# Releasing the even tiles' scores once the next chunk's keys are made

## The edit

The set that releases the even tiles' scores is filled one step after product 4 of the next chunk is in the order, and no longer after product 7. In the rounds of `alternate` the first even `s` step thus stands in the round of product 5, where it stood in that of `qkv.end`: three rounds earlier. Everything that follows it in the stream (`ext`, `lg.out`, `lt`) and what waits for `ext` (the second half of `sel`, `pv`) moves with it. No instruction is added or dropped; the waits on semaphores are worded as before, while the turns of the six shared PSUM banks, which are counted along the order, and the total weight by which a front is dealt out follow the new order.

```diff
@@ order_of_steps
     IDLE = ("idle",)
-    have_kv, have_logits, have_x1 = set(), set(), set()
+    have_k, have_logits, have_x1 = set(), set(), set()
...
         for n in range(8):
             yield ("qkv", b, c, n)
-        have_kv.add((b, c))
+            if n == 4:
+
+                have_k.add((b, c))
         yield ("qkv.end", b, c)
 
     def scores(b, c):
         for par in (ODD, EVEN):
-            while par == EVEN and c + 1 < NCH and (b, c + 1) not in have_kv:
+            while par == EVEN and c + 1 < NCH and (b, c + 1) not in have_k:
                 yield IDLE
             for hp in range(2):
                 yield ("s", b, c, par, hp)
...
-    sets = (have_kv, have_logits, have_x1)
+    sets = (have_k, have_logits, have_x1)
```

## The program it belongs to

```python
qkv = jnp.einsum('oc,bchw->bohw', w_qkv, x)
q, k_, v = jnp.split(qkv, 3, axis=1)
q_flat = q.reshape(B, h, d, L)
k_patch = _extract_patches(k_, KSIZE, PAD).reshape(B, h, d, k2, L)
v_patch = _extract_patches(v, KSIZE, PAD).reshape(B, h, d, k2, L)
logits = jnp.einsum('bhdl,bhdkl->bhkl', q_flat, k_patch)
attn = jax.nn.softmax(logits, axis=2)
attn_out = jnp.einsum('bhkl,bhdkl->bhdl', attn, v_patch).reshape(B, C, H, W)
...
out = alpha * conv_out + beta * attn_out
x = x + jnp.einsum('oc,bchw->bohw', w_proj, out)
...
x = x + _L1_conv_ref(_gn(x), L1_conv_w_off, L1_conv_b_off, L1_conv_w)
```

## The kernel as it stood

| | |
|---|---|
| time, median of 3 runs | 5120.31 us (5120.28 to 5121.21) |
| the profiled execution's own time | 5117.95 us |
| its span | 5116.1 us |
| TensorE matmul (PE) busy | 4809.1 us, 94% |
| VectorE (DVE) busy | 4390.4 us, 86% |
| ScalarE (ACT) busy | 2264.7 us, 44% |
| GpSimd (POOL) busy | 2266.5 us, 44% |
| mean granted TensorE clock | 0.985 of full |

### Its profile

One profiled execution on the slowest core, in us unless ns is written; L12 is line 12 of the kernel. 1 busy time (PEld: TensorE's weight loads), 2 busy tenths in 40 slices (PEclk: granted clock), 3 DMA queues, 4 the chain that ended last, 5 costly groups with the idle time before them and its releaser, 6 DMA issues. The chain is left out here.

```text
span 5116.1 us, 79746 instructions
## 1 busy us (share of the span) xinstructions
PE 4809.1 (94%) x26576; PEld 2621.2 (51%) x26576; DVE 4390.4 (86%) x11210; ACT 2264.7 (44%) x5368; POOL 2266.5 (44%) x2311
## 2 busy tenths in 40 slices
PE   7889999999999999999999999999999999998888
PEld 4545554455545555455554555545554555544343
DVE  5758898888988889888888888898888988989998
ACT  2244444344443444534444344444444344444554
POOL 0004444444444444444444444444444444445776
PEclk9989999999999999999999999999999999999999
DMA  5447888888788788878889788897887978889998
GB/s 170 149 132 255 275 276 303 307 271 281 275 322 286 270 287 276 329 273 277 279 286 333 255 283 277 283 335 255 290 280 275 334 266 274 275 306 345 388 397 349
DMA packets 495153, 1455.13 MB, mean 284 GB/s; under 512 B 47636, under 2 KB 117660, under 8 KB 494492
## 3 DMA queue, kind: packets, MB, share of 16 engines
q0 software_dynamic: 331776, 1208.11, 67.3%
q1 hardware_dynamic: 162972, 241.94, 13.3%
HBM read 1313.27 MB, written 136.59 MB: 283 GB/s over the span
## 5 line engine op out<-in xcount | busy, mean ns | idle before, releaser
L784 POOL DMA_INDIRECT G<-table,IDX x2304 | 2265.6, 983 | 2810.4 <-DVE V L1443 2075.8
L803 PE MATMUL ps<-VT,s_wconv 128*128 128x512 f32 x4608 | 2256.1, 613 | 61.6 <-DVE R L1227 61.1
L1443 DVE SCALAR_TENSOR_TENSOR V<-G,WT,V 128x256 f32<-128x256 f32 x4608 | 2019.0, 479 | 123.3 <-DVE V L1443 4.1
L1169 ACT ACTIVATE VT<-ps 128x512 f32<-128x512 f32 x1152 | 686.2, 596 | 2272.8 <-PE ps L1010 2271.3
L803 PEld LDWEIGHTS ps<-VT,s_wconv 128*128 128x128 f32 x4608 | 817.9, 192 | 862.6 <-issue 823.7
L1436 DVE SCALAR_TENSOR_TENSOR V<-G,WT 128x256 f32<-128x256 f32 x2304 | 1007.4, 478 | 129.0 <-ACT G L1158 83.7
L1010 PEld LDWEIGHTS ps<-s_ident,V 128*128 128x128 f32 x4608 | 571.1, 143 | 746.5 <-issue 743.2
L1158 ACT ACTIVATE G<-G,WT 128x256 f32<-128x256 f32 x1844 | 837.6, 499 | 108.1 <-DMA G<-table,IDX 106.9
L1189 DVE TENSOR_TENSOR E<-ps,s_band 128x512 f32<-128x512 f32 x1024 | 649.2, 681 | 238.5 <-PE ps L865 162.1
L1010 PE MATMUL ps<-s_ident,V 128*128 128x128 f32 x4608 | 705.1, 276 | 81.6 <-DVE V L1443 80.0
L841 PE MATMUL ps<-XN,s_wqk 128*128 128x512 f32 x1024 | 489.3, 605 | 19.4 <-ACT XN L1071 19.4
(11 more groups left out here) (102 smaller groups left out, 2650.4 us busy)
## 6 DMA issues: line engine op xcount, KB each, us to landing
table<-E SPq DMA_DIRECT2D x256, 256.0 KB, 6.7
G<-table,IDX POOLq DMA_INDIRECT x2304
X<-in_x SPq DMA_DIRECT2D x64, 512.0 KB, 8.5
x<-X SPq DMA_DIRECT2D x64, 512.0 KB, 6.8
R<-x SPq DMA_DIRECT2D x64, 512.0 KB
out<-R SPq DMA_DIRECT2D x64, 512.0 KB, 6.6
G<-in_x SPq DMA_DIRECT2D x56, 512.0 KB, 4.0
XN<-in_x SPq DMA_DIRECT2D x7, 512.0 KB, 10.3
```

The source lines that it names most:

```text
L784: e.indirect_dma_start(G[a % NG][:, :], None, T[b % 2], bass.IndirectOffsetOnAxis(ap=IDX[:, col:col + 1], axis=0)).then_inc(d_g[a % NG], 16)
L803: mm = e.matmul(CV[oh][:, :], s_wconv[:, h, t, oh * P:(oh + 1) * P], VT[U % 2][:, h, :], start=(t == 0 and h == 0), stop=(t == 8 and h == 1))
L1169: e.activation(VT[U % 2][:, :, 2 * P * pair:2 * P * (pair + 1)], BK[banks.place[use]][:, :].rearrange("p (h n) -> p h n", h=2), ACT.Copy). ...
L1443: e.scalar_tensor_tensor(vt[:, :], gt[:, q * C:(q + 1) * C], WT[:, col, q:q + 1], vt[:, :], ALU.mult, ALU.add).then_inc(lerp[q - 1], 1)
```

## Forecast, written ahead of the run

No work is removed, so only TensorE's idle time can be filled: its waits bound image 0's front, and later it is 9 tenths busy beside a nearly full VectorE. 5120 - 10 - 3 + 2 = 5109 us, range 5095 to 5123.

## Timing with the edit

Slower: a run takes 2.6% more time than it did.

| | before | after |
|---|---|---|
| median of 8 runs | 5120.45 us (5119.58 to 5121.36) | 5253.18 us (5247.73 to 5256.74) |
| span of the profiled execution | 5116.1 us | 5247.2 us |
| span until the first interpolation (image 0's front) | 403.4 us | 413.7 us |
| convolutions of images 0 to 6, pairs 0 to 95 and 120 to 143 | 3560.4 us | 3640.4 us |
| the same, pairs 96 to 119 | 739.9 us | 779.8 us |

The ratio is 1.0258, 95% interval 1.0247 to 1.0269: 133 us slower. A pair is one `lerp` step, two gathered tiles of 128 pixels; an image has 144. The rows by pair are cut from the trace at the first instruction of each `lerp`, and the half-clock row adds up the stretches of the span in which the granted clock was 0.5, that is 1.2 GHz.

What follows compares the result with a forecast made beforehand.

Steps and rivals of the forecast that it cites:

- The wait ahead of the extraction can be filled with value products: Before the logits' extraction (L880), TensorE's 2.10 us idle per chunk: two value products of 1.25 us each recover 1.4 us of it.
- 10 us to be won in image 0's front: Image 0's front, running alone: 1.4 us recovered ahead of the extraction in each of seven chunks, 10 us.
- VectorE's order costs 2 us: Later fronts: masks standing closer together in VectorE's order hold up interpolations, losing 2 us of 3 us recovered there.
- adverse case: Seven fronts beside a convolution: bunched masks cost TensorE 0.3 us in each of 56 chunks, 17 us; 5127 us, no own chance.
- The waits for interpolated pixels and the residual are not touched: TensorE's later waits, beside a nearly full VectorE: 80.0 and 61.1 us, which the change does not touch.

## Review

### Why the prediction was wrong

The forecast was 5109 us, with a chance of one half for a gain of over 0.2%; the kernel took 5253.18 us, 133 us more than before. Two causes were found, of like size, in runs that change one of them as nearly as the kernel allows. The order is that of the steps; the dealing is where in the convolution of the image before each step of a front falls:

| | dealing of before | dealing of after |
|---|---|---|
| order of before | 5120 us | 5169 us |
| order of after | 5172 us | 5253 us |
| even scores early, extraction at its old place | 5181 us | not run |

**Main cause, first half: the new order makes VectorE wait where TensorE is behind.** With the dealing as before, the order costs 51 us, or 61 where only the even scores come early and the extraction is held back by three idle rounds. VectorE takes its instructions in order. The even scores' first masks now stand directly behind value products 4 and 5, ahead of the projection's addition, its statistics and a pair's interpolation. In a stretch of image 2's convolution after the change (timeline: start and length in us; lines from 122 on stand two further down than in the kernel before):

```profile
1869.88 1.88 PE L948 MATMUL ps<-ACX,s_wproj 128*128 128x512 f32 x4
...
1871.51 1.86 DVE L1445 SCALAR_TENSOR_TENSOR V<-G,WT,V 128x256 f32<-128x256 f32 x4
...
1876.89 1.15 PE L846 MATMUL ps<-s_wv,XN 128*128 128x292 f32 x4
...
1877.97 1.20 PE L867 MATMUL ps<-QB,KP 64*128 64x192 f32 x12
...
1879.20 1.29 DVE L1191 TENSOR_TENSOR E<-ps,s_band 128x512 f32<-128x512 f32 x2 [5.83 <-PE ps L867]
...
1882.97 0.68 DVE L1221 TENSOR_TENSOR X<-ps,X 128x512 f32<-128x512 f32 x1
...
1883.71 1.20 PE L867 MATMUL ps<-QB,KP 64*128 64x192 f32 x12 [0.67 <-DVE X L1221]
...
1886.18 0.41 PE L916 MATMUL ps<-ACX,s_selp 32*128 32x176 bf16 x6 [1.28 <-DVE E L1191]
```

VectorE has run ahead and idles 5.83 us, until TensorE has worked off product 4, a contraction, a transpose, product 5 and the scores. Then TensorE waits for it in turn: 0.67 us for the bank of the projection, whose product had ended at 1871.76 and whose addition stood behind the mask, and 1.28 us for a bank of the weights. The same place before the change:

```profile
1829.94 0.68 DVE L1219 TENSOR_TENSOR X<-ps,X 128x512 f32<-128x512 f32 x1
...
1830.55 1.27 DVE L1344 BATCH_NORM_STATS2 st<-X 128x6 f32<-128x512 f32 x2
...
1831.74 0.86 DVE L1436 SCALAR_TENSOR_TENSOR V<-G,WT 128x256 f32<-128x256 f32 x2
```

There the addition, the statistics and an interpolation filled that time. With only VectorE's own list changed, so that these go first and the first even masks come just ahead of the next masks, the kernel took 5208.6 instead of 5253.18 us; with the extraction held back as well, 5135.98 instead of 5181.22 us. Both are 45 us. What is left in the latter case, 15 us, is for TensorE's earlier scores and the second even masks, and was not split. The Trainium skill says the same of the queue (PSUM — Partial Sum Buffer, Engine vs sequencer instructions: "ScalarE/VectorE/GpSimdE queues are strict FIFO"), and the trace agrees: this ready addition stood behind a mask that waited 5.83 us.

**Main cause, second half: the dealing.** The front of an image is dealt out by weight over the 144 pairs of gathered tiles of the convolution before it, and idle steps weigh too. The change drops 36 of them per image, so a front's total weight falls from 2868 to 2724, and most of it is dealt to other pairs of the convolution. The old order with the new dealing took 5169.18 us, 49 us more than before. The new order with the total weight restored, so that all from a front's last chunk on is dealt as before and most of what stands ahead of it too, took 5171.95, 81 us less than the change. Half of those 81 us, 40, sit where no even score stands: pairs 96 to 119 took 779.8 us over seven images after the change, 739.9 before and 739.6 with the tail dealt as before. The steps of the front there are the same in the same order. One of these stretches, of image 2, before and after (window; busy us and count of PE, PEld, DVE, ACT, POOL; granted clock, DMA share, GB/s):

```profile
2036.20:2142.00 105.80, 102.34 (x542) 52.57 (x541) 88.11 (x256) 53.91 (x118) 47.97 (x50) 1.00 0.89 320
```

```profile
2097.10:2209.20 112.10, 102.01 (x521) 52.40 (x518) 85.04 (x254) 51.89 (x113) 44.61 (x47) 0.95 0.83 293
```

It is 6.3 us longer. Matmuls are busy for as long as before, 21 fewer of them at a clock of 0.95 where it had been 1.00; TensorE's idle time grew by 6.6 us, from 3.5 to 10.1. Its waits in the stretch, before and after:

```profile
PE ps L962 <- ACT KP L1122: 1.8, 1, 1.8
PE ps L914 <- DVE E L1189: 1.4, 1, 1.4
PE ps L914 <- ACT VT L1169: 0.3, 1, 0.3
```

```profile
PE ps L964 <- ACT KP L1124: 4.0, 1, 4.0
PE ps L916 <- DVE E L1191: 3.1, 1, 3.1
PE ps L843 <- ACT XN L1073: 2.9, 1, 2.9
```

The same three waits of 4.0, 3.1 and 2.9 us stand in these pairs in images 0 to 5 after the change, and in the old order with the new dealing. With the tail dealt as before they are back at 1.8, 1.4 (1.9 in one image) and nothing. So it is these waits that the dealing makes there. Why the first two grew is not shown; the last of them can be read from the trace. After the change:

```profile
2114.40 1.51 ACT L1073 ACTIVATE XN<-XN,gn 128x512 f32<-128x512 f32 x2
...
2115.96 2.49 PE L843 MATMUL ps<-XN,s_wqk 128*128 128x512 f32 x4 [2.95 <-ACT XN L1073]
2118.24 3.11 PE L948 MATMUL ps<-ACX,s_wproj 128*128 128x512 f32 x4
...
2121.39 0.69 DVE L1221 TENSOR_TENSOR X<-ps,X 128x512 f32<-128x512 f32 x1 [4.37 <-PE ps L948]
```

The normalised input and the first query product of the next front now fall into the same half of a pair, so TensorE has nothing between them and waits 2.95 us. Just behind that wait the four records of the projection's first half took 3.11 us instead of 1.88, at half clock, and VectorE waited 4.37 us for them. Before, the query product stood in the next half of the pair, so that a contraction and transposes covered the normalising, and the trace has no wait of TensorE's array here:

```profile
2058.14 1.98 PE L803 MATMUL ps<-VT,s_wconv 128*128 128x512 f32 x4
...
2058.97 1.49 ACT L1071 ACTIVATE XN<-XN,gn 128x512 f32<-128x512 f32 x2
...
2059.96 0.60 PE L1010 MATMUL ps<-s_ident,V 128*128 128x128 f32 x4
...
2060.51 1.99 PE L841 MATMUL ps<-XN,s_wqk 128*128 128x512 f32 x4
...
2062.33 1.88 PE L946 MATMUL ps<-ACX,s_wproj 128*128 128x512 f32 x4
```

**The two together** cost 133 us, 33 more than 49 and 51. In the profiled executions TensorE's idle time grew by 29 us with the dealing alone, by 20 with the order alone and by 80 with both, its matmuls by 23, 34 and 51. So what is more than the sum is waits and not longer matmuls; at which place was not taken apart.

Step by step, as the forecast had it:

- *The wait ahead of the extraction can be filled with value products.* Right, and it fell from 29.8 to 7.4 us. Counting that as time won was the failed step: the wait came back as 39 us more ahead of the weights' spreading and 22 us ahead of the scores. Of 10 us to be won in image 0's front none came; the front took 413.7 us instead of 403.4. With VectorE's masks taken later in its own list it took 398.7, so about half of the 10 us can be had once VectorE does not stand at them.
- *VectorE's order costs 2 us (17 in the adverse case).* Mis-sized: the order costs 51 to 61 us. The sum has TensorE's waits alone: the forecast asked what TensorE would do while VectorE masks, and not where VectorE would stand while TensorE is behind. VectorE's wait before the first even masks grew from 28.6 to 169.1 us, and taking it away in VectorE's list gave 45 us back.
- *The waits for interpolated pixels and the residual are not touched.* Right: 80.0 and 61.1 us before, 76.5 and 66.0 after.
- *The dealing.* The forecast had no term for the change of the total weight, although it was known that the total follows the order. It costs 49 us by itself, as large an error as the one before.
- *The adverse case, 5127 us.* It lay above the forecast's own range, which ended at 5123. It named bunched masks, but at 0.3 us for each of 56 chunks; the loss that was measured is 2.4 us for each (133 / 56), both causes together.
- *The clock.* Not in the sum. Time at half clock grew from 150.2 to 242.3 us, and matmuls were busy for 216.7 us of it where they had been for 136.1. Half of those extra 81 us, 40 us, is an estimate of what the clock took out of the 51 us by which the matmuls grew. Of the extra 92 us at half clock, 78 lie in pairs 96 to 119, which the dealing disturbs: 81.9 us for 3.4. With the old order and the new dealing it is 75.1 us there. The clock was not tested by itself.

### What to carry to other kernels

A wait that is filled on one engine may only have moved: before moving a step forward, read what it will stand ahead of in the list of every engine that has a part in it, above all ready work on an in-order engine, and where that engine's partner is behind. Where work is dealt between two streams by a total, a step more or less shifts all that follows, and that has to be measured by itself: the old order under the new dealing, and the new order under the old. TensorE and VectorE were both near full here (94% and 86%), so a wait in one was soon a wait in the other.

### What the runs showed of the hardware that was not expected

The same wait did not always bring the lower clock. After the change the wait of 2.95 us ahead of the first query product stands at the same place in images 0 to 5. In image 2 the granted clock fell to 0.5, 1.2 GHz, at 2117.3 us, when TensorE had been back at work for 1.3 us; in images 0 and 5 it fell 0.5 and 0.8 us before the wait ended. In images 1, 3 and 4 it stayed at full, and the projection's four records behind it took 1.88 us, where they took 3.11 in image 2. The Trainium skill says in Advanced Engine Details and Errata, Clock Domains, that the array's clock is gated to 1.2 GHz when it is idle. The trace agrees on the level and on idle time going before it, but in three of six cases the same idle time was not followed by it. Nor does the sum of such stretches follow the time from kernel to kernel: it came to 150.2 us before and 242.3 us after, and with VectorE's masks later to 235.7 us, although that kernel was 45 us faster.
